# Hash attention, FFN, causal attention, FFN on eight cores: value products of a quad in one piece, matmuls on zeros in five waits of TensorE, and a new order of the steps

### What does this kernel compute?

```python
x = x + attn_a(layernorm(x))    # 16 heads of 8, scores masked by a hash bit of query and key
x = x + ffn(layernorm(x))       # token shift mix, r = sigmoid(xr W_r), k = relu(xk W_k)^2, out = r * (k W_v)
x = x + attn_b(layernorm(x))    # one head of 128, causal
x = x + ffn(layernorm(x))       # the same weights

# attn_a
qk = hidden @ qk_w.T + qk_b; v = hidden @ v_w.T + v_b
scores = einsum('bhqd,bhkd->bhqk', qkh, qkh) / sqrt(8) + where(hq == hk, 0, -10000)
ctx = einsum('bhqk,bhkd->bhqd', softmax(scores), vh)
```

### Which lines change?

Both halves of a quad's value products get the same slot, so that TensorE runs eight matmuls in a row where it ran four, a pair of scores, and four (PV_GAP is 0). A function keep_busy puts matmuls of the tile of zeros, 512 columns wide, into the bank that the next step will overwrite, ahead of that step's wait: one each before pre_sel 0, pre_sel 1, pre_n2 0 and the first value product ("pv 0"), two before c_turn 4. The value products start later in the order (PV_START 5.5 for 4.72, PV_LAG 3.5 for 2.97). The third unit of the rest folds the token mix of its first FFN into the weights, as others do already. SLOTS, both shift tables and the gaps in REST have new numbers; none of these adds or removes work. The shift tables and most of REST are left out here.

```diff
--- before.py
+++ after.py
@@ -94,32 +94,27 @@
...
-SLOTS = {"pre_sel 2": 0, "pre_n2 0": 0, "pre_v 0": 1.3, "pre_bits 0": 2.6, "pre_sel 3": 3.7, "pre_sel 4": 3.8, "fold": 17.1,
-         "pre_norm 2": 13.2, "pre_xn 2": 13.9, "pre_turn 2": 15.9, "pre_proj 2": 18.8, "pre_sq 2": 20.5, "pre_sel 5": 27.4,
-         "pre_n2 1": 24.2, "pre_len 0": 0.6, "pre_len 1": 24.8, "pre_v 1": 25.1, "pre_bits 1": 27.9, "pre_sel 6": 33.4, "pre_sel 7": 38.9, "pre_sel 8": 39.8,
-         "v_bias 0": 0.5, "v_bias 1": 39}
...
-PV_LAG, PV_START, PV_RATE, COMB_LAG = 2.97, 4.72, 0.93, 1.79
...
-COMB_FINE = (0.08, 0.1, 0.11, 0.13)
+SLOTS = {"pre_sel 2": 0, "pre_n2 0": 0, "pre_v 0": 1.2, "pre_bits 0": 3.5, "pre_sel 3": 3.1, "pre_sel 4": 4.3, "fold": 18.4,
+         "pre_norm 2": 13.5, "pre_xn 2": 15.2, "pre_turn 2": 14.1, "pre_proj 2": 19.3, "pre_sq 2": 20.4, "pre_sel 5": 23.4,
+         "pre_n2 1": 23.9, "pre_len 0": 1.4, "pre_len 1": 26, "pre_v 1": 25, "pre_bits 1": 27.6, "pre_sel 6": 33.4,
+         "pre_sel 7": 37.3, "pre_sel 8": 39.6, "v_bias 0": 7, "v_bias 1": 38.7}
...
+PV_LAG, PV_START, PV_RATE, PV_GAP, COMB_LAG = 3.5, 5.5, 0.93, 0, 1.79
+
+
+FILL = {"pre_sel 0": 1, "pv 0": 1, "c_turn 4": 2, "pre_n2 0": 1, "pre_sel 1": 1}
+COMB_FINE = (0.01, 0.03, 0.13, 0.14)
...
...
-    ((1, 0, 2, ('F2',)), 4.4, (0.2, 2.5, 1, 1.8, 1.4, 2.9, 0.9, 1.3, 2.3, 0, 3.5, 0.6, 0.8, 1.6, 1.8, 3.8, 0.1, 2.2, 1.7, 2.8, 0.2, 2.4, 1.3),
-     (0.01, 0.74, 0.07, 0.36, 0.49, 1.05, 0.34, 0.51, 0.74, 0.74, 0.74, 0.01)),
+    ((1, 0, 2, ('F1', 'F2')), 4.4, (0.1, 2, 1.6, 1.9, 1.7, 2.5, 0.9, 1.3, 2.2, 1.2, 2.2, 0.7, 0.8, 1.6, 2, 3.9, 0.5, 2.3, 1.4, 2.2, 0.4, 2.6, 3.8),
+     (0.01, 0.97, 0.34, 0.08, 0.11, 1.04, 0.01, 0.37, 1.95, 0.68, 1.45, 0.01)),
...
@@ -277,7 +272,7 @@
         for pair in range(2):
             timed.append((2 * n + pair, ("pair", i, q, kt, pair, n)))
         for half in range(2):
-            at = max(2 * n + half + PV_LAG, PV_START + PV_RATE * (2 * n + half))
+            at = max(2 * n + PV_LAG, PV_START + 2 * PV_RATE * n) + PV_GAP * half
             timed.append((at, ("pv", i, q, kt, n, half)))
         if ends[i, q] == n:
             timed.append((at + 0.1, ("evac", i, q, n)))
@@ -639,6 +634,11 @@
                 last = nc.tensor.transpose(to[:, n * P:(n + 1) * P], xn[:, N.i % 3, b, t, :], ident[:])
             last.then_inc(N.turned, 1)
 
+        def keep_busy(step, bank):
+
+            for _ in range(FILL.get(" ".join(map(str, step)), 0)):
+                nc.tensor.matmul(bank, warm[:, 0:P], warm[:], start=True, stop=True)
+
         def tensor_steps(pe, plan, order):
             for step in order:
                 name = step[0]
@@ -649,6 +649,7 @@
 
                     p, piece = step[1], PIECES[step[1]]
                     to = free_bank(pe, plan, step)
+                    keep_busy(step, to)
                     pe.wait_ge(*xT_at(p))
                     pe.wait_ge(w_256_ready, 1)
                     nc.tensor.matmul(to[:, 0:piece.width], w_256[:], xT_a[:, piece.b, piece.cols], start=True, stop=True).then_inc(HA.qk_summed, 1)
@@ -658,7 +659,9 @@
                     if b > 0:
                         continue
                     cols = slice(t0 * P, (t0 + tiles) * P)
-                    to = free_bank(pe, plan, step)[:, 0:tiles * P]
+                    bank = free_bank(pe, plan, step)
+                    keep_busy(step, bank)
+                    to = bank[:, 0:tiles * P]
                     pe.wait_ge(HA.lo_ready, sum((piece.b, piece.ts.start) < (b, t0 + tiles) for piece in PIECES))
                     if step[1] == 0:
                         pe.wait_ge(select_loaded, 16)
@@ -668,6 +671,7 @@
 
                     b = step[1]
                     by_head = free_bank(pe, plan, step, 1)
+                    keep_busy(step, by_head)
                     pe.wait_ge(HA.sq_ready, pieces_through(b))
                     nc.tensor.matmul(by_head[0:HEADS, 0:L], n2_of[:], qk_sq[:, b, :], start=True, stop=True).then_inc(HA.rows_summed, 1)
                     to = free_bank(pe, plan, step)
@@ -713,12 +717,13 @@
 
                     _, i, q, kt0, n, half = step
                     u = plan.units[i]
+                    g = i * NQ + q
+                    to = bank_of(plan, ("sums", g))
+                    if kt0 + half == 0:
+                        free_bank(pe, plan, ("sums", g))
+                        keep_busy(("pv", g), to)
                     pe.wait_ge(HA.exp_done, 2 * n + 2)
                     pe.wait_ge(HA.v_aug_ready if kt0 < T // 2 else HA.v_aug_rest, 2 * (u.b + 1))
-                    g = i * NQ + q
-                    if kt0 + half == 0:
-                        free_bank(pe, plan, ("sums", g))
-                    to = bank_of(plan, ("sums", g))
                     for r in range(half * u.keys_a_bank // 2, (half + 1) * u.keys_a_bank // 2):
                         for h in range(HQ):
                             kt = kt0 + r
@@ -737,7 +742,9 @@
                     last.then_inc(HA.u_turned, 1)
                 elif name == "f_turn":
                     N, u = FFN[step[1]], plan.rest[step[2]]
-                    turn(pe, N, u.i, u.b, u.ts, free_bank(pe, plan, step))
+                    to = free_bank(pe, plan, step)
+                    keep_busy(step, to)
+                    turn(pe, N, u.i, u.b, u.ts, to)
                 elif name == "f_k":
                     N, u = FFN[step[1]], plan.rest[step[2]]
                     to = free_bank(pe, plan, step)[:, 0:u.width]
@@ -771,7 +778,9 @@
                     last.then_inc(N.v_summed, 1)
                 elif name == "c_turn":
                     u = plan.rest[step[1]]
-                    turn(pe, CA, u.i, u.b, u.ts, free_bank(pe, plan, step))
+                    to = free_bank(pe, plan, step)
+                    keep_busy(step, to)
+                    turn(pe, CA, u.i, u.b, u.ts, to)
                 elif name in ("c_q", "c_k"):
                     u = plan.rest[step[1]]
                     to = free_bank(pe, plan, step)
```

More of the change, by code:

```diff
@@ L93, in done @@
         return self.before + t - self.t0 + 1
-SLOTS = {"pre_sel 2": 0, "pre_n2 0": 0, "pre_v 0": 1.3, "pre_bits 0": 2.6, "pre_sel 3": 3.7, "pre_sel 4": 3.8, "fold": 17.1,
-         "pre_norm 2": 13.2, "pre_xn 2": 13.9, "pre_turn 2": 15.9, "pre_proj 2": 18.8, "pre_sq 2": 20.5, "pre_sel 5": 27.4,
-         "pre_n2 1": 24.2, "pre_len 0": 0.6, "pre_len 1": 24.8, "pre_v 1": 25.1, "pre_bits 1": 27.9, "pre_sel 6": 33.4, "pre_sel 7": 38.9, "pre_sel 8": 39.8,
-         "v_bias 0": 0.5, "v_bias 1": 39}
[L101 to L104, removed]
[6 rows of a table removed]
-                "pre_sq": 0.6, "pre_v 0": 0.2, "pre_xn": 0.5}
-SCALAR_SHIFT = {"c_k": -0.2, "c_norm": -0.3, "c_norm 0": -0.1, "c_norm 1": 1.9, "c_pturn": -0.4, "c_pturn 1 3": 0.7,
[3 rows of a table removed]
-                "f_v F2 1": 0.9, "f_xn": -0.5, "f_xn F2 2": 0.4, "fold": -2, "pre_bits": 1.6, "pre_bits 1": 0.8,
-                "pre_n2": -0.1, "pre_n2 1": 0.3, "pre_norm": 1, "pre_sel": -0.2, "pre_sel 7": 0.4, "pre_sq": 0.4,
-                "pre_turn": 2.2, "pre_xn": 4.2}
-PV_LAG, PV_START, PV_RATE, COMB_LAG = 2.97, 4.72, 0.93, 1.79
-COMB_FINE = (0.08, 0.1, 0.11, 0.13)
+SLOTS = {"pre_sel 2": 0, "pre_n2 0": 0, "pre_v 0": 1.2, "pre_bits 0": 3.5, "pre_sel 3": 3.1, "pre_sel 4": 4.3, "fold": 18.4,
[3 rows of a table added]
+VECTOR_SHIFT = {"c_aggr 0": -0.3, "c_k": 0.5, "c_norm": -0.2, "c_pturn 1 2": 0.9, "c_pturn 1 3": 2.5, "c_score": 0.3,
+                "c_score 0 1": -1.2, "c_var 2": -0.4, "c_xn": -0.4, "f_add F2 1": -1.2, "f_v": 0.3, "pre_n2": -0.9,
+                "pre_norm": -4.4, "pre_xn": -1.5, "f_var F2 3": 1.1, "pre_len 1": 1.3, "pre_sel 6": -1.7, "pre_sel 5": 3.7,
[4 rows of a table added]
+SCALAR_SHIFT = {"c_pv 4 3": 1.4, "c_turn": -0.6, "c_v": -0.2, "f_r": 0.2, "comb_total 2 1": 0.5, "comb_total 1 2": 0.6,
[4 rows of a table added]
+PV_LAG, PV_START, PV_RATE, PV_GAP, COMB_LAG = 3.5, 5.5, 0.93, 0, 1.79
+FILL = {"pre_sel 0": 1, "pv 0": 1, "c_turn 4": 2, "pre_n2 0": 1, "pre_sel 1": 1}
+COMB_FINE = (0.01, 0.03, 0.13, 0.14)
 COMB_STEPS = ("comb_total", "comb_rec", "comb_ctx", "comb_add")
```

### What does the profiler show before the change?

How to read it: one execution, slowest core, us unless ns; L and a number is a source line. 1 busy time by engine, 2 the same in 40 slices (tenths; PEclk the granted TensorE clock), 3 DMA queues, 4 the chain that set the end, 5 groups by cost and what they waited for, 6 DMA issues and landing times.

```text
span 145.5 us, 3287 instructions; the slowest of 8 cores (137.4 to 145.5 us)
## 1 busy us (share of the span) xinstructions
PE 129.8 (89%) x1129; PEld 61.9 (43%) x1129; DVE 94.0 (65%) x391; ACT 96.1 (66%) x166; POOL 24.7 (17%) x39
## 2 busy tenths in 40 slices
PE   6787949999999999999999999998999679598990
PEld 2242612222232245444334443443355459386880
DVE  2764791171746754977867751679956997987641
ACT  3146795657458957787988898779694436547460
POOL 2371040002000100040241000014000150611200
PEclk9999985555589999999999999999999999999997
DMA  3840000000000231000000000000000000000111
GB/s 71 213 156 0 0 2 5 0 0 0 0 5 0 74 92 56 5 0 2 0 5 0 0 5 0 0 5 0 2 5 2 0 30 6 5 0 0 38 38 47
DMA packets 2676, 3.15 MB, mean 22 GB/s; under 512 B 352, under 2 KB 2144, under 8 KB 2656
## 3 DMA queue, kind: packets, MB, share of 16 engines
q1 hardware_dynamic: 2656, 2.91, 7.1%
HBM read 2.12 MB, written 0.79 MB: 20 GB/s over the span
## 4 chain that ended last, share of the span: by engine, by line
PE 69%; DVE 12%; ACT 8%; issue 4%; DMA 2%; POOL 2%; SPq 1%; DVEq 0%; ACTq 0%
PE banks L725 25%; PE banks L708 12%; ACT e_buf L894 6%; PE banks L736 4%; PE banks L639 3%; PE banks L813 3%; PE banks L780 2%; DMA x_all<-x 2%; PE banks L798 2%; POOL rstd L564 2%; PE banks L770 2%; PE banks L654 2%; DVE stats L950 2%; DVE xn L571 2%; PE banks L751 2%
## 5 line engine op out<-in xcount | busy, mean ns | idle before, releaser
L894 ACT ACTIVATE e_buf<-banks 128x1024 f32<-128x1024 f32 x64 | 63.7, 1029 | 18.3 <-PE banks L708 18.1
L725 PE MATMUL banks<-e_buf,v_aug 128*32 128x256 f32 x512 | 46.2, 440 | 2.0 <-issue 1.7
L708 PE MATMUL banks<-q,k 32*128 32x256 f16 x256 | 27.2, 295 | 0.5 <-ACT e_buf L894 0.4
L564 POOL TENSOR_TENSOR rstd<-var_eps,minus_half 128x2 f32<-128x2 f32 (+2 forms) x18 | 12.2, 680 | 90.5 <-DVE var_eps L963 90.4
L708 PEld LDWEIGHTS banks<-q,k 32*128 32x128 f16 x256 | 7.4, 94 | 29.4 <-issue 15.9
L725 PEld LDWEIGHTS banks<-e_buf,v_aug 128*32 128x32 f32 x512 | 11.0, 115 | 17.4 <-issue 12.3
L1086 DVE COPY u_sb<-banks 128x256 f32<-128x256 f32 x16 | 6.8, 423 | 11.3 <-PE banks L725 11.0
L571 DVE TENSOR_SCALAR xn<-x_all,mean_var,rstd 128x128 f32<-128x128 f32 x32 | 9.9, 346 | 1.2 <-POOL rstd L564 1.1
L1097 DVE SCALAR_TENSOR_TENSOR w_sel<-banks,hq 128x8 f32<-128x8 f32 x32 | 3.8, 160 | 10.1 <-PE banks L736 10.0
L950 DVE BATCH_NORM_STATS2 stats<-x_all 128x6 f32<-128x128 f32 x32 | 7.8, 282 | 2.4 <-DMA x_all<-x 2.2
L639 PE MATMUL banks<-ident,xn 128*128 128x128 f32 x32 | 7.5, 311 | 1.9 <-DVE xn L571 1.3
(11 more groups left out here) (130 smaller groups left out, 198.1 us busy)
## 6 DMA issues: line engine op xcount, KB each, us to landing
k<-halves_dram SPq DMA_DIRECT2D x8, 64.0 KB, 2.3
rest_in<-w_rest SPq DMA_DIRECT2D x1, 448.0 KB, 6.3
out<-x_all SPq DMA_DIRECT2D x3, 128.0 KB, 1.8
attn_in<-w_attn SPq DMA_DIRECT2D x1, 277.0 KB, 5.3
x_all<-x SPq DMA_DIRECT2D x2, 128.0 KB, 3.1
select_in<-select SPq DMA_DIRECT2D x1, 256.0 KB, 5.5
x_all<-x SPq DMA_DIRECT2D x1, 256.0 KB, 5.7
halves_dram<-hi SPq DMA_DIRECT2D x1, 128.0 KB, 2.3
```

The source lines that it names most:

```text
L564: nc.gpsimd.tensor_tensor(rstd[:, N.i, b, tiles], var_eps[:, N.i, b, tiles], minus_half[:, 0:len(ts)], ALU.pow).then_inc(N.pow_ready, 1)
L708: last = nc.tensor.matmul(s_buf[pair][:, h, r * u.width:(r + 1) * u.width], k16[own, u.b, q, (kt0 + r) * P:(kt0 + r + 1) * P], q16[own, u. ...
L725: last = nc.tensor.matmul(to[32 * h:32 * h + 32, 0:u.width], v_aug[:, u.b, kt, q * HQ + h, :], e_buf[:, n % E_BUFS, h, r * u.width:(r + 1) ...
L894: nc.scalar.activation(e_buf[:, n % E_BUFS, 2 * pair:2 * pair + 2, :], s_buf[pair], ACT.Exp, scale=SCALE_A / SPLIT ** 2).then_inc(HA.exp_d ...
```

### How long did it take before?

| | before |
|---|---|
| median of 3 runs (lowest, highest) | 149.14 us (148.64, 150.59) |
| profiled execution's own time | 147.3 us |
| its span on the slowest core (core 3) | 145.5 us |
| spans of the 8 cores | 137.4 to 145.5 us |
| PE busy on core 3 | 129.8 us (89%) |
| ACT busy, DVE busy on core 3 | 96.1 us (66%), 94.0 us (65%) |
| chain that ended last: PE, DVE, ACT | 69%, 12%, 8% |
| granted clock on core 3 in 21 to 24, 30 to 33, 42 to 45 us | 0.50, 0.50, 1.00 |
| granted clock on core 0 in the same three stretches | 1.00, 1.00, 1.00 |
| TensorE idle just before the first value product, core 3, core 0 | 1.72, 1.71 us |
| ScalarE waiting for scores ahead of L894 in 18 to 115 us, core 3 | 16.1 us |
| ScalarE waiting for scores ahead of L894 in 20 to 110 us, core 0 | 8.3 us |

### What was expected?

The prediction took TensorE to bound the kernel through the quads, with the clock setting the slowest core. It summed 149.1 - 8.1 (clock) - 1 (shape, net) = 140.0, and said 141.0 us for clock losses that remain, range 137.5 to 148.0.

### What happened to the run time?

Change in run time: -7.5%.

The kernel takes 138.03 us (median of 4 runs, 137.45 to 138.76) where the one before takes 148.89 us; the ratio is 0.925, with an interval of 0.9197 to 0.9304. That is 10.9 us or 7.5% less. The forecast was 141.0 us.

The account below looks back on a forecast made before the run.

Parts of the forecast that it names:

- the clock sets the slowest core: Whole kernel: same program, core 0 at clock 0.988 ended at 137.4 us, core 3 at 0.924 at 145.5, 8.1 us later.
- on most cores, likely on all, the clock no longer falls there: At the wait ahead of the first value product: zeros and a later start keep the clock, up to 8.1 us off.
- the shape at the full clock: In the quads: fewer switches between value products and scores save some 0.06 us per quad, about 2 us over 32.
- the uneven supply of scores to ScalarE: In the quads: 1.1 us of products stand between two pairs of scores, cutting the gain of about 2 us to 1 net.
- falls that remain: At the first value products or in the tail: some cores may still lose part of the clock; 140.0 becomes 141.
- The way to the other side: In the quads: one core still falls, longer product blocks starve ScalarE, places fit worse; 150.5 us; slower by over 2% 0.07.

### Why was the prediction near in its time and only in part right in its cause?

**The outcome and its main cause.** The kernel went from 148.9 to 138.0 us. The main cause is that a long fall of TensorE's clock near 20 us, at the first value products, is gone from the slowest core. Before, 7 of 8 cores spent 10.3 to 20.5 us at a granted clock of 0.50 there; after, 2 of 8 cores do, for 3.4 us. Two sets of edits in the change reach this, each by its own way.

The first is the shape of TensorE's work in a quad (4 heads, 2 key tiles, 256 queries): eight value products in a row and, as a consequence, often two pairs of scores next to each other. It makes the fall short. Put into the kernel before by itself, this one edit took it from 149.6 to 140.7 us, 8.9 us. The fall was still there on 7 of 8 cores, but lasted 3.4 us. Cores with a mean clock of 0.995 or above ended at 133.3 to 134.3 us, where the one such core before ended at 136.0.

The second is the matmuls on zeros together with the new places of the other steps. They mostly avoid the fall. With both, and the value products in two halves as before, two runs took 137.6 and 137.9 us, as fast as the change, and two took 144.4 and 144.9, with two and three cores at a mean clock of 0.925 to 0.94. Alone they did little: zeros alone took the kernel before from 149.6 to 147.4 us, the new places alone from 149.3 to 146.8. So the gains don't add up, and in the change each set covers for the other. The shape adds that no run is left with a long fall (the highest of the four runs of the change is 138.8 us).

**Right: the clock sets the slowest core.** It was argued from one core that kept its clock and ended at 137.4 us where the slowest ended at 145.5. In the 14 runs of the kernel before that stood beside the experiments, no core with a mean clock below 0.945 ended before 142.5 us, and all but one of those at 0.988 ended at 137.4 to 138.1.

**Half right: "on most cores, likely on all, the clock no longer falls there".** This was the main term, 8.1 us, and it was put down to the matmul on zeros in the wait and to the later start of the value products. In the profiled execution 6 of 8 cores did not fall there, and with the zeros taken out of the change 7 of 8 did. So the zeros do this work in the new order, where the wait is shorter. In the old order they did not: issued at the head of the wait they left 1.44 us of 1.72 idle, 3 of 8 cores still fell for 17 to 20.5 us, and the kernel took 147.4 us. In the new order 0.2 to 0.6 us was left. Which of the six matmuls on zeros counts was not taken apart.

What failed is the price. Without the zeros the full change took 141.3 us, only 3.3 more, because its falls are short. The prediction took a fall as there or not there and overlooked that it has a length. Before, TensorE on the slowest core was busy in all of 24 to 42 us and was not given its clock back until about 41 us; with whole products it got it back after 3.4 us. The Trainium skill, "TensorE: Matmul & The Clock Gate", Part 1, says that the gate's ratio follows how busy TensorE has been recently. The traces agree that activity matters, since the fall follows a wait. But busy time as the profile counts it did not bring the clock back: half a quad's products alternating with single pairs of scores kept TensorE as fully busy as anything else.

What in the new shape brings the clock back is only partly taken apart. With eight products in a row but both pairs of scores on the same rows of the array, so that they don't overlap, the fall lasted 6.8 to 10.3 us on six cores and 3.4 on a seventh. That lies between the 3.4 us of the full shape and the 10.3 to 20.5 of before. So the products in a row count, and the overlap of the scores most likely does too. By what measure the chip weighs them stays open.

**Wrong in size: the shape at the full clock.** The estimate, for fewer switches between products and scores, was 0.06 us saved for a quad, 2 us in all, halved for the uneven supply of scores to ScalarE. Measured from start to start, the value products of a quad went from 2 x 0.58 to 1.01 us, and two pairs of scores from 2 x 0.32 to 0.33. That is 0.15 and 0.31 us, 0.46 us for a quad whose pairs are adjacent (20 of 32 after the change). The second term wasn't in the prediction at all. It exists because the four heads of a quad use four different groups of 32 rows of the array. With both pairs on the same two groups of rows, they took 0.53 us. The Trainium skill, "TensorEngine Tiling (Array Packing)", section Tiling Modes, says that tiles operate independently and can run in parallel, and that a change of the tiling mode drains TensorE. The first is what the 0.33 us show; the second agrees with the 0.15 us saved on the products, but no run separated it.

Summed over the quads this is at most 20 x 0.31 + 32 x 0.15 = 11 us less of TensorE's time, since some of the adjacent pairs still wait for an exponential between them. Yet a core with a mean clock of 0.995 or above gained only 3.7 us from the shape in the new order (134.6 to 130.9 at the earliest) and some 2 in the old one (136.0 to 133.3 at the earliest, 134.3 at the latest). The rest turned into waits: after the change TensorE waits 1.2 to 1.5 us in all for exponentials ahead of the scores, 1.9 to 2.6 for the copy of the sums, and its matmul time between 20 and 100 us, in which it also does work that came later before, falls only from 78.5 to 76.1 us on the two cores whose clock stayed up in it.

**Near by compensation.** The forecast of 141.0 lay 3.0 us too high, and it came that near by luck as well: two terms missed in opposite directions. A core that keeps its clock was to gain 1 us on the 137.4 of before, and falls that remain were to cost 1 us. Measured, the core that kept its clock ended at 131.3 us, 6.1 below the 137.4, and the slowest, with the falls that remain, 4.7 us behind it at 136.0. On that slowest core the clock is at 0.61 and 0.82 in 18 to 24 us, and seven of eight cores fall at 54 to 64 us, for 3.4 to 6.8 us at 0.50. These later falls come after an idle stretch of TensorE that is new:

```profile
53.88 0.39 PE L712 MATMUL banks<-q,k 32*128 32x256 f16 x4
56.39 0.66 PE L741 MATMUL banks<-ident,u_sb 128*128 128x128 f32 x2 [2.12 <-DVE u_sb L1095]
56.98 1.94 PE L730 MATMUL banks<-e_buf,v_aug 128*32 128x256 f32 x16
```

This is the timeline of PE on the slowest core after the change. TensorE has done all it may and waits for VectorE, which stands in its list at the hash bits of the next batch and at the sums of the group before, and only then copies the sums at 55.81 us. With the value products in two halves again the same wait was 0.36 us, and no core fell there. So the best run of that kernel (137.61 us) is as fast as the best with the change (137.45), though its cores at the full clock take some 3.7 us longer. So at its best the shape gives back in these later falls about what it gains; what it saves is the long fall of the other runs, 144.4 and 144.9 us.

**The way to the other side** that was named, long blocks of products starving ScalarE, did not come. At the lower clock a quad whose pairs stand next to each other costs TensorE 1.87 + 0.55 = 2.42 us with whole products, and 2 x (1.01 + 0.54) = 3.10 before, and ScalarE waited 11.5 us for scores on the slowest core where it had waited 16.1.

### What carries over to other kernels?

Where matmuls use only part of the array, put those that use different rows or columns next to each other, and look at the time from start to start, not at the busy share: TensorE was busy without a gap here, and up to 0.46 us a quad could still be saved. A clock that has fallen costs by how long it stays down, so compare how often it falls and how long, on all cores, between two orders of the same work. Zeros issued at the head of a wait leave the rest of the wait idle: they helped where the order had made the wait short (0.2 to 0.6 us left, 0 to 2 cores of 8 fell), and less where it was long (1.44 us left, 3 of 8 fell). Take each part of a change out as well as putting it in alone: here two sets of edits removed the same loss, and either kind of test alone would have priced them wrong.

### What was not expected of the hardware?

- TensorE can be busy throughout for 15 us and more and be held at 1.2 GHz: before, on the slowest core, 3.00 us busy of 3.00 at a granted clock of 0.50, in every stretch of 3 us from 24 to 39 us. With the value products of a quad in a row, the same matmuls in another order, the clock was back at 2.4 GHz after 3.4 us.
- Eight float16 matmuls with 32 rows each, on four groups of rows, take 0.33 us from start to start at 2.4 GHz, as long as four of them; on two groups of rows they take 0.53.
- The same program on the same chip keeps its clock on some cores and not on others: in 14 runs of the kernel before, 17 of the 112 cores had a mean clock of 0.985 or above.
